# Second gather stage in pairs of node tiles, with a map from slot to token in place of rows scattered to slots

## The chip, the cores and the metric

One core of a Trainium2 chip runs the kernel. Its engines work side by side: TensorE (PE, with its weight loads as PEld), VectorE (DVE), ScalarE (ACT), GpSimd (POOL) and SyncE (SP). Each has its own list of instructions and goes through it in order; they wait for one another by semaphores. SP and ACT issue plain DMA transfers; POOL issues the indirect ones, which gather or scatter rows by a list of indices. The metric is the device time of one execution in microseconds (us), lower is better.

## The reference

A graph of 12,500 nodes with 256 features goes through an attention layer over its edges, a dense mixture of eight experts, a mean layer over the edges, and a routed mixture of eight experts. Each of the four adds to x what it makes of a normalized x. The last two are those that the change touches:

```python
summed = segment_sum(x[src], dst, num_segments=n)
deg = segment_sum(ones_like(src), dst, num_segments=n)
agg = summed / maximum(deg, 1.0)[:, None]
out = concatenate([x, agg], axis=-1) @ weight
out = out / norm(out, axis=-1, keepdims=True) + bias
...
probs = softmax(x @ gate_w + gate_b)
idx = argmax(probs, axis=-1)
pos = (cumsum(one_hot, axis=0) * one_hot).sum(-1) - 1
kept = pos < C
buf = zeros((E, C, D)).at[idx, pos_safe].set(x, mode='drop')
ybuf = einsum('ecf,efd->ecd', relu(einsum('ecd,edf->ecf', buf, w1) + b1), w2) + b2
y = nan_to_num(ybuf[idx, pos_g] * (prb * kept)[:, None])
```

There are 212,500 edges, sorted by destination, about 17 for a node. A token's slot is its expert and its place in that expert's list, in the order of tokens; a token past the capacity C is dropped.

## The kernel before

The nodes form 98 tiles of 128, the edges tiles of 128 as well. After the preparation and the attention layer (`prepare` to `attend_mix`, which takes two node tiles a turn of its loop), `mean_route` goes through the node tiles one by one, and `experts` through the slots of each expert in chunks of 256 rows.

In `mean_route` a node tile n needs 16 edge tiles, and then "mini" pieces of two more, in an inner loop of a length read from a table (one piece for each tile here: 196 gathers of two for 98 tiles). The work of a tile is spread over the engines:

- SP stages the source and destination numbers of the next tile's edges (L1832), loads the tile's own rows XL and X2 (L1843, L1844) and stages the minis (L1850).
- POOL gathers 128 rows of 256 numbers for each edge tile (L1869): 16 of them, and two for the mini. After the twelfth it scatters the finished rows XR of tile n-2 to their slots in `buf` (L1876); each row has normalized x, x, the probability and the token's number. For that it waits for `slot_ok`.
- DVE writes for each edge tile the 128 by 128 matrix S that says which edge belongs to which node (L1915), and finishes the tile before: mean (L1948 to L1950), norm by a root of eight short steps (L1939 to L1943), new x (L1961), layer norm (L1964 to L1970), and, behind the mini loop, the logits (L1977) up to the slot (L1998).
- PE adds S times rows into one sum (L2040, each product in two passes), and between these sums turns the mean (L2048), projects it (L2057), turns the normalized rows (L2064), makes the logits (L2071) and the position in the expert's list (L2077, L2078).
- ACT copies what PE turned (L2129, L2139), squares (L2132), and takes the exponentials (L2142).

Two buffers by the tile's parity hold rows and S. SP stages tile n+1 when PE has used up tile n-1 (`used`). So the next gathers follow from POOL's own list, from the staging, and from the slot of tile n-2 ahead of the scatter. `hold` (L505) marks that a wait is over.

In `experts` SP loads XN, the chunk's normalized rows (L2250), as soon as the chunk before is turned, and XB, their x, probability and token (L2253). PE turns XN (L2364), multiplies (L2375, L2386); DVE finishes the outputs YR of the chunk before (L2309 to L2320), and POOL scatters them to `out` by token (L2267) and waits for their landing (L2272). All slots in `buf` that no token holds must have a number out of bounds as their token; for that, SP fills `buf` during `attend_mix` (49 transfers `buf<-empty`).

## Time and profile before

| | us |
|---|---|
| median of 3 runs | 7967.32 |
| lowest, highest | 7941.14, 7985.96 |
| the profiled execution | 7982.08 |
| its span | 7980.4 |

| busy in the span | PE | PEld | DVE | ACT | POOL |
|---|---|---|---|---|---|
| us | 5377.0 | 4750.0 | 4426.4 | 1815.1 | 4111.7 |
| share | 67% | 60% | 55% | 23% | 52% |

Shares of the whole span mix phases with different limits, so the rows below are taken phase by phase. The granted TensorE clock, the mean over the span, was 0.823 of full speed. In a row, "idle before" is the time for which the engine stood still ahead of the instruction, with what ended it; "issue" is time in which it waited for nothing that the profile shows, "remote" a signal that the trace puts on no instruction.

### The profile page before, as it was taken

The numbers are of one execution on the slowest core, as the hardware profiler recorded it, in microseconds if no ns is written. First come the engines' busy times: TensorE is split into PE (matmuls) and PEld (weight loads), VectorE is DVE, ScalarE is ACT, GpSimd is POOL, SyncE is SP. The second block draws the span as 40 slices with busy tenths as digits, with TensorE's granted clock in tenths as the row PEclk, the third lists the DMA queues.
The fourth block names the chain that finished last, engine by engine and source line by source line (L and its number), as shares of the span: only waits on it lengthen the run. The fifth ranks groups of instructions, "written<-read, shape, count | busy, mean of one in ns | idle before, by whom it ended". The sixth has DMA issues, their size and how long they took to land. (4 is left out here: it accounts for less than half of the span.)

```text
span 7980.4 us, 122116 instructions
## 1 busy us (share of the span) xinstructions
PE 5377.0 (67%) x32110; PEld 4750.0 (60%) x32111; DVE 4426.4 (55%) x11426; ACT 1815.1 (23%) x4248; POOL 4111.7 (52%) x4036
## 2 busy tenths in 40 slices
PE   5259988899898888898864444444444444444787
PEld 4248888788788888888863333333333333333787
DVE  6347777777777777777743333333333333333666
ACT  3103333333333333333330000000000000000454
POOL 1455555556555655565525555555555555554111
PEclk9569999999999999999986666767766666766899
DMA  7544444444444554444423333333333333332221
GB/s 211 143 112 130 127 126 129 126 120 130 129 117 128 135 132 120 128 132 116 127 57 94 95 92 93 92 93 92 92 90 92 87 85 85 86 86 73 97 86 47
DMA packets 655808, 863.86 MB, mean 108 GB/s; under 512 B 284222, under 2 KB 464144, under 8 KB 654754
## 3 DMA queue, kind: packets, MB, share of 16 engines
q0 software_dynamic: 183296, 501.40, 23.4%
q1 hardware_dynamic: 441004, 321.15, 14.7%
q10 hardware_dynamic: 31094, 35.88, 1.3%
q8 instruction: 250, 4.10, 0.2%
q14 instruction: 164, 1.34, 0.1%
HBM read 753.54 MB, written 155.36 MB: 114 GB/s over the span
## 5 line engine op out<-in xcount | busy, mean ns | idle before, releaser
L1258 POOL DMA_INDIRECT m_ring<-tab_a,m_src x1764 | 1957.6, 1110 | 1401.8 <-DMA m_dstb<-dst_p 840.6
L1869 POOL DMA_INDIRECT eb_rows<-tab_b,eb_src x1568 | 1542.2, 984 | 483.2 <-issue 477.4
L2040 PE MATMUL eb_acc<-eb_rows,eb_S 128*128 128x257 f32 x3528 | 1132.0, 473 | 487.5 <-issue 248.1
L2040 PEld LDWEIGHTS eb_acc<-eb_rows,eb_S 128*128 128x128 f32 x3528 | 803.7, 239 | 685.1 <-issue 549.3
L1555 PE MATMUL m_acc<-m_V,m_S 128*128 128x264 f32 x3528 | 918.4, 407 | 14.1 <-issue 13.7
L1555 PEld LDWEIGHTS m_acc<-m_V,m_S 128*128 128x128 f32 x3528 | 683.7, 203 | 127.1 <-issue 21.6
L2077 PE MATMUL r_ps_c<-roh,tri 128*128 128x8 bf16 x98 | 16.3, 166 | 1070.8 <-issue 638.8
L538 DVE TENSOR_TENSOR mh_low<-mh_full,mh_high 128x512 fp32r<-128x512 f32 x784 | 542.3, 692 | 336.6 <-ACT mh_full L1683 267.6
L1670 ACT ACTIVATE mh_full<-m_ps,bn_b,bn_s 128x256 f32<-128x256 f32 x784 | 399.9, 561 | 1196.1 <-DVE mh_low L538 560.6
L1683 ACT ACTIVATE mh_high<-m_ps,bn_b,bn_s 128x256 fp32r<-128x256 f32 x784 | 441.5, 563 | 989.3 <-PE m_ps L550 522.7
L2077 PEld LDWEIGHTS r_ps_c<-roh,tri 128*128 128x128 bf16 x98 | 10.2, 104 | 1094.2 <-issue 1094.2
L1977 DVE TENSOR_TENSOR rlg<-r_ps_l,rgb 128x8 f32<-128x8 f32 x98 | 16.3, 166 | 1064.2 <-remote 1017.6
L1341 DVE TENSOR_TENSOR m_V<-m_ring,m_V 128x1280 f32<-128x1280 f32 (+1 forms) x392 | 532.7, 1359 | 60.9 <-issue 5.4
L1876 POOL DMA_INDIRECT buf<-rXR,rslot_i x98 | 106.1, 1083 | 835.1 <-DVE rslot_i L1998 633.3
L550 PE MATMUL m_ps<-mh_low,mW_high 128*128 128x256 f32 x1568 | 358.0, 309 | 253.3 <-issue 193.6
L1540 PEld LDWEIGHTS m_psE<-q,m_ST 128*128 128x128 f32 x3528 | 455.3, 199 | 105.3 <-issue 99.4
L1540 PE MATMUL m_psE<-q,m_ST 128*128 (+1 forms) x3528 | 447.1, 259 | 87.8 <-DVE m_ST L1306 54.5
L1306 DVE TENSOR_SCALAR m_ST<-m_dstb,m_col 128x640 f32<-128x640 int32 (+1 forms) x392 | 406.9, 1038 | 130.9 <-issue 89.0
L1454 DVE SCALAR_TENSOR_TENSOR macc<-m_psY,mwg,macc 128x256 f32<-128x256 f32 x784 | 341.4, 477 | 240.1 <-remote 187.2
L1683 ACT ACTIVATE mh_full<-m_ps,bn_b,bn_s 128x256 f32<-128x256 f32 x784 | 440.9, 562 | 0.0
L550 PEld LDWEIGHTS m_ps<-mh_low,mW_high 128*128 128x128 f32 x1568 | 254.5, 201 | 296.0 <-issue 295.3
L550 PE MATMUL m_ps<-mXT_low,mW_high 128*128 128x256 f32 x1568 | 377.9, 323 | 30.3 <-issue 29.5
(347 smaller groups left out, 11662.8 us busy)
## 6 DMA issues: line engine op xcount, KB each, us to landing
m_dstb<-dst_p SPq DMA_DIRECT2D x196, 320.0 KB
m_dstb<-dst_p SPq DMA_DIRECT2D x196, 256.0 KB
buf<-empty SPq DMA_DIRECT2D x49, 771.0 KB
m_ring<-tab_a,m_src POOLq DMA_INDIRECT x1764
eb_rows<-tab_b,eb_src POOLq DMA_INDIRECT x1568
xw_stage<-in_L_ffn_w_dram ACTq DMA_DIRECT2D x16, 1024.0 KB
over<-b_blank SPq DMA_DIRECT2D x9, 1452.0 KB
mOV<-over SPq DMA_DIRECT2D x49, 264.0 KB
```

The source lines that it names most:

```text
L538: return nc.vector.tensor_tensor(low, full, high.bitcast(FP32), SUB)
L550: last = nc.tensor.matmul(out, x[i], y[j], start=n == 0, stop=n == len(steps) - 1)
L1258: gp.indirect_dma_start(out=ring[:, j, :], out_offset=None, in_=scratch["tab_a"], in_offset=bass.IndirectOffsetOnAxis(ap=src[:, j:j + 1], ...
L1306: nc.vector.tensor_scalar(ST[s.side][:, 0:s.size, :], dstb[s.side][:, 0:s.size * P].rearrange("q (p c) -> q c p", c=s.size), node_col[s.pa ...
L1341: nc.vector.tensor_tensor(to[:, 0:size, 0:D].rearrange("p t (h o) -> p t h o", h=H), got[:, :, 0:D].rearrange("p t (h o) -> p t h o", h=H) ...
L1454: nc.vector.scalar_tensor_tensor(acc[p][:, j, :], psY[:, j * D:(j + 1) * D], wg[p][:, j, e:e + 1], acc[p][:, j, :], MUL, ADD).then_inc(y_o ...
L1540: last_i = nc.tensor.matmul(psE[s.side][:, j * 16:j * 16 + 2 * H], ST[s.side][:, j, :], k["q"][:, bass.ds(s.n, 1), :].rearrange("p x c -> ...
L1555: last_i = nc.tensor.matmul(ps_acc[s.par][:, 0:NA], S[:, s.first + j, :], V[s.side][:, j, :], start=s.first + j == 0, stop=s.first + j == ...
L1670: ins = nc.scalar.activation(hf1[:, m, :], ps1[:, m * T2:(m + 1) * T2], ACT.Relu, bias=bn_b[0][:, c:c + 1], scale=bn_s[0][:, c:c + 1])
L1683: ins = nc.scalar.activation(part[:, m, :], ps2[:, m * T2:(m + 1) * T2], ACT.Relu, bias=bn_b[1][:, c:c + 1], scale=bn_s[1][:, c:c + 1])
L1869: gp.indirect_dma_start(out=rows_[par][:, to, 0:D], out_offset=None, in_=scratch["tab_b"], in_offset=bass.IndirectOffsetOnAxis(ap=index[:, ...
L2040: return nc.tensor.matmul(ps_acc[par][:, 0:NR], S[par][:, j, :], rows_[par][:, j, :], start=start, stop=False)
```

## The change

`mean_route` now takes two node tiles at a time, 49 pairs q. Nearly every step of DVE, ACT and PE works on both: the short steps of DVE are of 2 or 16 numbers a row and no more of 1 or 8, so there are 53 counted steps for a pair and before 35 for a tile; a root has 11 steps where it had 8. A tile always has 18 edge tiles; the inner mini loops are gone. Tiles with more are in a list, run through once at the start (`excess`; an empty list runs one dummy piece), and their rest is stored and added by DVE (`collect`).

The rows of a tile are no more scattered to slots. SP stores them in the order of tokens (`keep`, to xl2 and x3p). In their place DVE makes, for each tile, two 128 by 128 one-hots, of the slot's row and of its column times the token's number plus one, and PE adds their products into a map of all slots (`enter`). At the end DVE turns the map into two tables: `get`, the token of each slot (0 if none), and `put`, the same with a number out of bounds where there is none. `experts` has POOL gather the rows of a chunk by `get` (XN from xl2, then `got` from x3p, copied to XB) and scatter the outputs by `put`. The fills of `buf` are gone, and so are SP's loads of XN and XB.

SP stages pair q+1 when PE has summed pair q-1, all four of its halves. The order of waits on SP in a turn is: load of pair q, staging of q+1, keeping of q-1.

On POOL, in the loop of `mean_route`, this stood for one node tile before (`eb_rows` are the gathered rows, `buf` the slots, `visits` the table of the mini's length):

```order
L1869 DMA eb_rows<-tab_b,eb_src 128x256 x12
L1876 DMA buf<-rXR,rslot_i 18816x514
L1869 DMA eb_rows<-tab_b,eb_src 128x256 x4
L1798 TENSOR_LOAD visits
L1798 ISA x2
L1799 UNCONDITIONAL_BRANCH
L1800 ISA
L1869 DMA eb_rows<-tab_b,eb_src_m 128x256 x2
```

A pair is now one row of 36 gathers (`L1902 DMA eb_rows<-tab_b,eb_src 128x256 x36`) behind one wait: the scatter, its wait and the loop inside are gone.

On PE, for one node tile before (`eb_acc` is the sum, `r_ps_g` the turned mean, `r_ps_o` the projection, `r_ps_t` the turned rows, `r_ps_l` the logits, `r_ps_c` the position):

```order
L2077 MATMUL r_ps_c<-roh,tri 128x8
L2078 MATMUL r_ps_c<-rbefore,ones 128x8
L2040 MATMUL eb_acc<-eb_rows,eb_S 128x257 x4
L2048 MATMUL r_ps_g<-ident,rXL 128x128 x2
L2048 MATMUL r_ps_g<-ident,rG 128x128 x2
L2040 MATMUL eb_acc<-eb_rows,eb_S 128x257 x4
L2057 MATMUL r_ps_o<-rWn,rGT 128x256 x4
L2040 MATMUL eb_acc<-eb_rows,eb_S 128x257 x8
L2064 MATMUL r_ps_t<-ident,rXR 128x128 x2
```

and now for a pair, from the projection on (`r_ps_map` is the map):

```order
L2184 MATMUL r_ps_o<-rWn,rGT 128x256 x8
L2162 MATMUL eb_acc<-eb_rows,eb_S 128x257 x9
L2192 MATMUL r_ps_t<-ident,rXR 128x128 x4
L2201 MATMUL r_ps_l<-rWg,rxT 128x8 x4
L2162 MATMUL eb_acc<-eb_rows,eb_S 128x257 x9
L2209 MATMUL r_ps_l<-roh,tri 128x8
L2210 MATMUL r_ps_l<-rbefore,ones 128x8
L2211 MATMUL r_ps_l<-roh,tri 128x8
L2212 MATMUL r_ps_l<-roh,ones 128x8
L2213 MATMUL r_ps_l<-rbefore,ones 128x8
L2162 MATMUL eb_acc<-eb_rows,eb_S 128x257 x9
L2220 MATMUL r_ps_map<-rin_col,rin_place 128x128 x2
```

The last nine products of the pair's sum stand behind the map's. The position of a pair stands in the same turn as its logits, where a tile's stood one turn later.

On POOL in `experts`, a chunk was the two scatters of L2267 and their wait; now it is:

```order
L2389 COPY xget<-get 128x2
L2394 DMA xXN<-xl,xget 128x256 x2
L2394 DMA xgot<-x3p,xget 128x257 x2
L2401 DMA out_dram<-xYR,xtok 12500x256 x2
L2404 ISA
L2413 ISA
L2413 COPY xput<-put 128x2
L2420 ISA
L2420 COPY xXB<-xgot 128x514
```

XN and XB came from SP before; the gathers for the next chunk now stand behind the send of this one and its landing.

The core of the diff:

```diff
-                    if e == 6:
-                        sp.dma_start(scratch["buf"][bass.ds(q.n * (FILL * P), FILL * P), :].rearrange("(t p) f -> p t f", p=P),
-                                     scratch["empty"].rearrange("p (x f) -> p x f", x=1).to_broadcast([P, FILL, XW])).then_inc(filled, 16)
...
+            def stage(q):
+                if has(q, 2):
+                    sp.wait_ge(summed, q.n * 4 - 4)
+                    hold(sp, passed)
+                for j in pair:
+                    e0 = sp.value_load(k["visits"][0:1, bass.ds(q.n * 2 + j, 1)], min_val=0, max_val=ET * P)
+                    for to, name in ((src_s, "src_p"), (dst_s, "dst_p")):
+                        sp.dma_start(to[q.par][:, j, :], scratch[name][bass.ds(e0, WT * P)].rearrange("(p c) -> p c", c=WT))\
+                            .then_inc(staged[q.par], 16)
...
+            def keep(q):
+
+                sp.wait_ge(oh_ok, q.n + 1)
+                hold(sp, passed)
+                sp.dma_start(rows(scratch["xl2"], q), XR[q.par][:, :, 0:D]).then_inc(kept[q.par], 16)
+                sp.dma_start(rows(scratch["x3p"], q), XR[q.par][:, :, D:XW]).then_inc(kept[q.par], 16)
...
+            def body(q):
+                load(q)
+                if has(q, 1) and not last(q):
+                    stage(q.next())
+                if has(q, 1):
+                    keep(q.prev())
+            groups(sp, body)
...
-                gp.indirect_dma_start(out=scratch["buf"], out_offset=bass.IndirectOffsetOnAxis(ap=slot_i[par][:, 0:1], axis=0),
-                                      in_=XR[par][:, :], in_offset=None,
-                                      bounds_check=NX * SLOTS - 1, oob_is_err=False).then_inc(sent[par], 16)
...
+            def body(q):
+                gp.wait_ge(staged[q.par], q.half * 64 + 64)
                 hold(gp, passed)
...
-                    if c == 2 and has(n, 2):
-                        scatter(n - 2, half - 1, par)
...
+                gather(q, 0)
+                if not has(q, 1):
+                    excess(gp, "r_pool", nothing, piece, nothing)
+                gather(q, 1)
+            groups(gp, body)
...
+            def collect(q, j):
+
+                v.wait_ge(summed, q.n * 4 + 2 * (j + 1))
+                hold(v, passed)
+                v.wait_ge(g_in[q.par], q.half * 48 + 48)
+                hold(v, passed)
+                nc.vector.tensor_tensor(M[q.par][:, j, :], ps_acc[j][:, 0:NR], M[q.par][:, j, :], ADD).then_inc(M_ok, 1)
...
+                step(nc.vector.tensor_scalar(col_i[:, :], slot[:, :], 1.0 / P, 0.5 / P - 0.5, MUL, ADD))
+                step(nc.vector.tensor_copy(col[:, :], col_i[:, :]))
+                step(nc.vector.scalar_tensor_tensor(place[:, :], col[:, :], -float(P), slot[:, :], MUL, ADD))
+                if has(q, 1):
+                    v.wait_ge(mapped, n)
+                    hold(v, passed)
+                v.wait_ge(tok_ok, n + 4)
+                hold(v, passed)
+                for j in pair:
+                    step(nc.vector.tensor_scalar(in_place[:, j, :], k["iota"][:, :], place[:, j:j + 1], None, ALU.is_equal))
+                    step(nc.vector.tensor_scalar(in_col[:, j, :], k["iota"][:, :], col[:, j:j + 1], tok[:, j:j + 1], ALU.is_equal, MUL))
+                v.sem_inc(slot_ok, 1)
...
+            def body(q):
+                part = finish(q.prev()) if has(q, 1) else iter((0, 0, 0, 0))
+                if has(q, 1):
+                    collect(q.prev(), 1)
+                next(part)
+                if not last(q):
+                    build(q.next(), 0)
+                next(part)
+                if not last(q):
+                    build(q.next(), 1)
+                next(part)
+                collect(q, 0)
+                next(part)
+            groups(v, body)
...
+            def enter(q):
+
+                pe.wait_ge(slot_ok, q.n + 1)
+                hold(pe, passed)
+                for j in pair:
+                    last_i = nc.tensor.matmul(ps_map[:, 0:P], in_place[:, j, :], in_col[:, j, :], start=False, stop=False)
+                last_i.then_inc(mapped, 1)
...
+            def body(q):
+                if has(q, 1):
+                    turn_mean(q.prev())
+                    project(q.prev())
+                sum_up(q, 0, 0)
+                if has(q, 1):
+                    turn(q.prev())
+                    router(q.prev())
+                sum_up(q, 0, 1)
+                if has(q, 1):
+                    position(q.prev())
+                sum_up(q, 1, 0)
+                if has(q, 1):
+                    enter(q.prev())
+                sum_up(q, 1, 1)
...
-            def chunk(g, row, e, par, first):
-                sp.wait_ge(T_ok, g + 1)
-                sp.dma_start(XN[:, :, :], rows(row)[:, :, 0:D]).then_inc(n_in, 16)
...
+            def fetch(g, col):
+
+                gp.wait_ge(T_ok, g + 1)
+                hold(gp, passed)
+                gp.tensor_copy(get[:, :], k["get"][:, bass.ds(col, CT)]).then_inc(get_ok, 1)
+                gp.wait_ge(get_ok, g + 1)
+                hold(gp, passed)
+                for to, of, done in ((XN, "xl2", n_in), (got, "x3p", got_in)):
+                    for j in range(CT):
+                        gp.indirect_dma_start(out=to[:, j, :], out_offset=None, in_=scratch[of],
+                                              in_offset=bass.IndirectOffsetOnAxis(ap=get[:, j:j + 1], axis=0)).then_inc(done, 16)
+
+            def send(g):
...
+            def chunk(g, col, e, par, first):
+                fetch(g, col)
+                send(g)
+                gp.wait_ge(r_free, g + 1)
+                hold(gp, passed)
+                gp.tensor_copy(put[:, bass.ds(g % 2, 1), :].rearrange("p x t -> p (x t)"), k["put"][:, bass.ds(col, CT)]).then_inc(put_ok, 1)
+                gp.wait_ge(n_in, g * (16 * CT) + 16 * CT)
+                hold(gp, passed)
+                gp.wait_ge(got_in, g * (16 * CT) + 16 * CT)
+                hold(gp, passed)
+                gp.wait_ge(put_ok, g + 1)
+                hold(gp, passed)
+                gp.tensor_copy(XB[:, bass.ds(g % 2, 1), :, :].rearrange("p x t f -> p (x t) f"), got[:, :, :]).then_inc(r_in, 1)
+                gp.wait_ge(r_in, g + 2)
+                hold(gp, passed)
```

## Rows read from the trace of the kernel before

**Rows 1.** Windows: stretch, its length, busy us of PE, PEld, DVE, ACT, POOL; clock

```profile
420.00:4157.00 3737.00, 3258.53 (x22055) 2996.99 (x22055) 2708.12 (x5357) 1252.20 (x2646) 2080.11 (x1967) 0.93 0.47 123
4157.00:7380.00 3223.00, 1477.05 (x5587) 1157.82 (x5587) 1131.82 (x4707) 178.86 (x588) 1833.74 (x1862) 0.69 0.32 89
7410.00:7980.00 570.00, 482.02 (x3700) 463.82 (x3700) 383.32 (x806) 290.70 (x694) 74.74 (x76) 0.95 0.22 70
```

**Rows 2.** Groups by line, 3000 us of mean_route: busy, mean ns, idle before

```profile
L1876 POOL DMA_INDIRECT buf<-rXR,rslot_i x92 | 99.7, 1084 | 770.6 <-DVE rslot_i L1998 569.0 <-issue 201.6
```

**Rows 3.** Waits in the same 3000 us: total, times, longest

```profile
DVE rlg L1977 <- remote: 1004.4, 90, 15.8
POOL buf L1876 <- DVE rslot_i L1998: 569.0, 72, 8.4
```

**Rows 4.** Timeline of one node tile: start, us, engine, line, operation, idle before

```profile
5802.72 0.16 DVE L1948 TENSOR_SCALAR rrd<-eb_acc 128x1 f32<-128x1 f32 x1 [0.56 <-issue]
5804.98 1.27 POOL L1876 DMA_INDIRECT buf<-rXR,rslot_i  x1 [10.15 <-issue]
5809.33 1.90 PE L2040 MATMUL eb_acc<-eb_rows,eb_S 128*128 128x257 f32 x8
5818.66 0.51 PE L2071 MATMUL r_ps_l<-rWg,rxT 128*128 128x8 f32 x4
5828.06 0.95 POOL L1869 DMA_INDIRECT eb_rows<-tab_b,eb_src  x1 [0.30 <-issue]
5831.61 0.17 DVE L1977 TENSOR_TENSOR rlg<-r_ps_l,rgb 128x8 f32<-128x8 f32 x1 [14.05 <-remote]
5834.52 3.77 PE L2040 MATMUL eb_acc<-eb_rows,eb_S 128*128 128x257 f32 x8
5836.67 1.04 POOL L1876 DMA_INDIRECT buf<-rXR,rslot_i  x1 [7.66 <-DVE rslot_i L1998]
5838.94 2.61 PE L2040 MATMUL eb_acc<-eb_rows,eb_S 128*128 128x257 f32 x8
```

**Rows 5.** Timeline at mean_route's start, up to the end of the first gathers

```profile
4157.77 0.34 SPq L1832 DMA_DIRECT2D eb_src<-src_p  x1
4158.21 0.39 SPq L1832 DMA_DIRECT2D eb_dst<-dst_p  x1
4159.93 0.38 SPq L1832 DMA_DIRECT2D eb_dst<-dst_p  x1
4161.70 1.10 POOL L1869 DMA_INDIRECT eb_rows<-tab_b,eb_src  x1 [5.82 <-DMA eb_dst<-dst_p]
4188.74 0.27 PE L2109 MATMUL eb_acc<-zeros 128*128 128x257 bf16 x1
4203.96 0.95 POOL L1869 DMA_INDIRECT eb_rows<-tab_b,eb_src  x1 [0.30 <-issue]
4204.73 0.16 DVE L1948 TENSOR_SCALAR rrd<-eb_acc 128x1 f32<-128x1 f32 x1 [37.82 <-remote]
```

**Rows 6.** Timeline of the second node tile, where the logits came early

```profile
4213.37 0.95 POOL L1869 DMA_INDIRECT eb_rows<-tab_b,eb_src_m  x1 [8.46 <-DMA eb_dst_m<-dst_p]
4224.20 0.17 DVE L1977 TENSOR_TENSOR rlg<-r_ps_l,rgb 128x8 f32<-128x8 f32 x1 [3.00 <-issue]
```

**Rows 7.** Window after a long wait of PE; PEclk is its clock

```profile
5834.00:5838.00 4.00, 3.67 (x10) 2.88 (x11) 2.89 (x13) 0.00 (x0) 1.04 (x1) 0.50 0.02 0
```

**Rows 8.** Timeline of one chunk in experts, and line 2272's waits for landed rows

```profile
7538.53 0.69 DVE L2320 TENSOR_TENSOR xYR<-xC,xXB 128x512 f32<-128x512 f32 x1
7540.10 0.98 POOL L2267 DMA_INDIRECT out_dram<-xYR,xtok  x1 [11.32 <-DVE xYR L2320]
7550.19 0.60 PE L2364 MATMUL x_ps_t<-ident,xXN 128*128 128x128 f32 x4
L2272 POOLq EVENT_SEMAPHORE  x4: 17/17/17, 7544.5 to 7585.3; - x4
```

**Rows 9.** Page, DMA issues: queue, count, KB each

```profile
buf<-empty SPq DMA_DIRECT2D x49, 771.0 KB
```

More of the change, by code:

```diff
@@ new lines, in after @@
+            def after(it, n):
+                sp.wait_ge(o_U_ok, it + 2)
+                hold(sp, passed)
+                sp.dma_start(scratch["over"][bass.ds(n * P, P), 0:NR], o_U[:, :]).then_inc(o_kept, 16)
+                sp.wait_ge(o_kept, it * 16 + 16)
+                hold(sp, passed)
+            excess(sp, "r_sp", nothing, piece, after)
+            def body(q):
[4 more added lines that the diff above has]
+                    keep(q.prev())
@@ L2018, in _, with before @@
-            tiles(v, "r_dve", tile)
-            for _ in finish(NT - 1, NT // 2 - 1, 1):
-                pass
+            for j in pair:
+                build(Group(0, 0, 0), j)
+            v.wait_ge(w_in, 64)
+            v.wait_ge(tok_ok, 3)
+            v.wait_ge(o_node_ok, 1)
+            def before(it, n):
+                nc.vector.tensor_tensor(o_nodes[:, :], k["iota"][:, :],
+                                        o_node[:, bass.ds(n, 1)].to_broadcast([P, P]), ADD).then_inc(o_nodes_ok, 1)
+                v.wait_ge(o_nodes_ok, it + 1)
+                hold(v, passed)
@@ new lines, in _, with sum_up @@
+            excess(pe, "r_pe", before, piece, after)
+            def sum_up(q, j, c):
+                pe.wait_ge(gathered[q.par][j][c], q.half * (16 * HW) + 16 * HW)
+                pe.wait_ge(S_ok, q.n * 4 + (2 * j + c + 1))
+                if c == 0 and has(q, 1):
+                    pe.wait_ge(M_ok, q.n * 2 + (j - 1))
+                hold(pe, passed)
+                for t in range(c * HW, (c + 1) * HW):
+                    last_i = nc.tensor.matmul(ps_acc[j][:, 0:NR], S[q.par][j][:, t, :], rows_[q.par][j][:, t, :],
+                                              start=t == 0, stop=t == WT - 1)
+                last_i.then_inc(summed, 1)
@@ L2120, in _ @@
+            groups(pe, body)
+            turn_mean(end)
+            project(end)
+            turn(end)
+            router(end)
+            position(end)
+            enter(end)
+            nc.tensor.matmul(ps_map[:, 0:P], k["zeros"][:, 0:P], k["zeros"][:, 0:P], start=False, stop=True).then_inc(maps_ok, 1)
+            nc.tensor.matmul(ps_l[0:1, TO:TO + NX], ones[:, 0:1], before_[Q % 2][:, :], start=True, stop=True).then_inc(tot_ps, 1)
         @block.scalar
         def _(s):
-            s.sem_inc(acc_free, 2)
```

674 lines of the change are left out of this document (348 added, 326 removed).

## The prediction

> **What bounds the kernel now.** I read the windows by phase first. In attend_mix PE is busy 3258.5 of 3737 us at a clock of 0.93; mean_route takes 3223 us, in which PE is busy 1477 us and POOL 1834 us at a clock of 0.69; experts is bound by PE again, 482 of 570 us [rows 1]. The change lies in mean_route, where no engine is full, so I looked there for what ends each wait. The groups by line give its pace: 92 scatters of line 1876 in 3000 us, so 32.6 us a node tile and 65.2 us for two [rows 2]. The waits give the reason: POOL waits at that scatter for the slot (L1998), and ahead of the slot DVE waits 90 times, 11.2 us each, for the router's logits, 1004 of the 3000 us [rows 3].
>
> The timeline of one tile shows what this wait is [rows 4]. DVE starts the tile's chain (means, projection, norm, router) at 5802.72. POOL's scatter at 5804.98 begins an unbroken run of gathers, one every 0.95 + 0.30 = 1.25 us, up to 5829.01. PE has finished the router by 5819.17, but DVE starts on the logits only at 5831.61, 2.6 us after the last gather. So the logits are not late because PE is: PE's signal reaches DVE when the gathers stop. Then 5.1 us pass to the next scatter. A tile is 24.0 us of gathers, 2.6 us after them, 5.1 us of routing: 31.7 us.
>
> Two other places bear on this. The phase begins with an unbroken run of 4161.70 to 4204.91 us, as two tiles are ready at once. PE closes the first tile's sum at 4189.01; DVE starts on it at 4204.73, with the end of the run [rows 5]. Against it, in the second tile a run started at 4213.37 and the logits were taken at 4224.20, 10.8 us into it, with no delay [rows 6]. What is signalled early in a run passes (10.8 us: yes; 14.2 us in the tile above: no), what comes later waits for the run's end. I do not know the mechanism.
>
> **The change, part by part.** The sum is made against the profiled execution, 7982 us; the median of the runs shown is 7967 us, so 15 us come off at the end.
>
> *POOL loses its wait.* The scatter and its wait for the slot (569 + 202 us of the idle time ahead of L1876 in 3000 us [rows 2]) go. A pair is 36 gathers in one run, 36 x 1.25 = 45.0 us, against 2 x 24.0. If nothing else bound, a pair would take 45 us and not 65.2.
>
> *What POOL waits for instead.* Gathers of pair q wait for its staged edge numbers, and SP stages them when PE has summed pair q-2. PE closes that sum behind enter, the product that writes the map, and this waits for the slots of pair q-3. So a run cannot begin before one whole chain of a pair has ended since the run before it was released. The period of a pair is therefore the longer of 45 us and the chain from one closed sum to the next. Behind POOL's new wait is nothing but gathers; behind PE's wait for the one-hots stands only the last half of a sum, but staging and POOL wait for it.
>
> *That chain, with the rows.* (a) Staging: four loads with their register work took 4157.77 to 4160.31, 2.5 us, and from the end of the load it waited for to the first gather 3.1 us passed [rows 5]: 5.6 us. (b) Where the logits fall in the run: now the chain reaches the router's end 16.4 us after its start [rows 4]. For a pair, four more transposes, eight more projection products, a second square, second norm steps and six more root steps add about 4 to 6 us by the durations of such steps, so the logits are ready some 21 us after the chain's start, 15 to 16 us into the run, later than the 14.2 us that did not pass. So I expect them to wait for the run's end: 45.0 us from its start, and 2.6 us. (c) From the logits on: now 2.9 us pass to PE's next sum (5831.61 to 5834.52); a pair has three more such steps and three more position products, 0.9 us: 3.8. Then PE sums 9 edge tiles, 18 rows of the trace, at the clock it has after a long wait: the granted clock is 0.50, half speed, from 5834 to 5838 [rows 7]; 8 rows took 3.77, the next 8 took 2.61, and at full speed 8 take 1.90 [rows 4], so 18 rows take 3.8 + 2.6 + 0.5 = 6.9 us. DVE's collect, slot and one-hots (some 15 short steps, about 3.5 us) lie beside it. Then enter, 0.6 us, and the other 18 rows at full speed, 4.3 us. Together 15.6 us.
>
> A pair: 5.6 + 45.0 + 2.6 + 15.6 = 68.8 us, against 65.2 now. POOL's two waits of 8.4 us ([rows 2], over 92) do go, but the slow part of routing, staging and summing, which now overlaps the gathers, comes behind them. 49 x 3.6 = +176 us. The bounds: at full clock throughout, 18 rows take 4.3 us and the pair 66; with staging in 4 us, 64.5. Where PE's signal for the turned rows, some 2 us ahead of the logits, is late as well, the router and another half sum come behind the run, and the pair takes 72 to 73. If signals passed at once, the chain would take some 37 us (16.4 + 5 to the router's end, 15.6 from the logits on), and the 45 us of gathers would bind. So 45 to 73, and I take 68.8 because the start of the phase has a run of nearly this length (43.2 us), and there the signal came at its end [rows 5].
>
> The Trainium skill, "SBUF — State Buffer", section "Who interferes with whom", names a shared pair of ports for DVE and GpSimd alone, and none that PE or a DMA shares with an engine. By that rule a run of gathers would hold PE up nowhere, and the pair would take 45 us (the first rival below); the waits of 11.2 us in the trace [rows 3] do not agree with it.
>
> *Ends of the phase.* The list of full tiles is run through once, with one dummy piece between the first 18 gathers and the rest, and the last pair's chain is longer than a tile's: +10 us, 0 to 40.
>
> *Experts.* XN comes by two POOL gathers behind the send and its landing, no more by SP. Now YR is ready at 7539.22, the send starts 0.9 us later, its rows land at 7544.5, and the next chunk's transposes want XN at 7550.19, 11.0 us after YR [rows 8]. After: 0.9 + 4.4, three small copies with their waits (no row; I take 1 to 2 us), and two gathers that land as the sends do, 4.4: 11.2 us. Late by 0.2 us, between 0 and 2; with 38 chunks (76 sends [rows 1]) that is +10 us, 0 to 75.
>
> *attend_mix* loses 49 fills of 771 KB [rows 9]. PE is the bound there [rows 1] and hides them: -5 us, -40 to 0.
>
> Sum: 7982 + 176 + 10 + 10 - 5 = 8173; less 15: **8160 us**, +2.4%.
>
> **The rivals.** *Gathers bind (faster).* If the late signals come from something that goes with the change, such as the inner loops of two edge tiles with their register loads, which DVE enters shortly before its logits and which go away, nothing is late and the pair takes 45 to 47 us: 49 x -19 = -930, some 7050 us. For it: I know no mechanism, and a run's age and DVE's place in its loop go together in every tile. Against: in rows 5 DVE waited at another line and was held too. *In between (faster).* Signals pass slowly, and the routing gets through part of the 32 us for which it would wait: 52 to 62 us a pair, 7330 to 7820. Against: none of the 90 waits of rows 3 looks like it in the tile shown. *No difference.* The costs of (a) and (c) are at their lower ends and the pair stays at 64 to 66: 7930 to 8030. *Experts wait for POOL.* At the upper end, 75 us on top of any of these. *Later still.* 72 to 73 us a pair: 8320 to 8400; part of the forecast's own range.
>
> **How the numbers follow.** My forecast (66 to 73 us a pair) has a chance of 0.55, no difference 0.12, in between 0.18, gathers bind 0.15. The forecast's own range is 8020 to 8400. For 8 in 10 the range reaches down into the in-between case: 7330 to 8400 leaves out the gathers' case and little above. A run of this kernel tells about 0.5%, 40 us, from no change. Slower by more than that: 0.53 from the forecast and 0.03 from no difference, 0.56. Within it: 0.02 from the forecast, 0.07 from no difference and 0.02 from in between, 0.11. Faster: 0.02, 0.16 and 0.15, 0.33.
>
> **What would show it.** Right: gathers in runs of 36, 45 us each, with POOL idle 20 to 28 us between them; L2026 (logits) starting 2 to 3 us behind each run with some 30 us of waiting ahead of it; a clock of 0.5 in the half sum behind L2210. Wrong: logits within a run; POOL idle under 10 us a pair; the phase under 3000 us. The step that would make it wrong is (b), that a run holds up PE's signal whatever the rest of the program does. In experts, L2364's wait for XN shows the last term.

## The result and the profile after

The changed kernel took 8226 us (median of 10 runs, 8197 to 8261), the kernel before 7970 us beside it (10 runs): 1.032 of the time before, 95% interval 1.030 to 1.035. The forecast was 8160 us.

The profiled execution of the changed kernel took 8232.5 us. Its windows by phase, with the columns of [rows 1]:

```profile
420.00:4205.00 3785.00, 3277.04 (x22055) 3008.30 (x22055) 2705.88 (x5347) 1252.30 (x2646) 2070.86 (x1965) 0.92 0.43 111
4205.00:7590.00 3385.00, 1694.06 (x5736) 1286.26 (x5736) 946.86 (x3397) 133.81 (x392) 1729.55 (x1771) 0.69 0.33 92
7590.00:8231.00 641.00, 487.58 (x3711) 463.32 (x3711) 408.98 (x828) 296.76 (x702) 286.84 (x342) 0.92 0.24 72
```

Against [rows 1], `mean_route` is 162 us longer (3385 for 3223) although DVE has less to do in it (947 for 1132 us) and POOL too (1730 for 1834). `experts` took 641 us where the stretch from 7380 us to the end was 600 before, and `attend_mix` 3785 for 3737. The three differences make up the 250 us between the two profiled executions.

The groups by line and the waits, taken over 3000 us of `mean_route` (4300 to 7300), answer to [rows 2, 3]. The group of POOL's gathers (busy, mean ns, idle before):

```profile
L1902 POOL DMA_INDIRECT eb_rows<-tab_b,eb_src x1586 | 1553.5, 979 | 1447.8 <-DMA eb_dst<-dst_p 978.1 <-issue 469.7
```

DVE's longest waits (total, times, longest):

```profile
DVE eb_sum L1960 <- DMA xg<-in_x_dram: 832.3, 42, 66.7
DVE rlg L2026 <- remote: 410.2, 37, 15.8
DVE eb_sum L1960 <- PE eb_acc L2162: 355.6, 46, 22.0
```

POOL's 770.6 us of waiting at the scatter are gone, and 978 us of waiting for staged edge numbers have come, some 22 us ahead of each of 44 runs. DVE's wait for the logits has shrunk from 1004 to 410 us (and 78 more put down to "issue"); in its place it waits 1188 us at L1960, `collect`, for a tile's sum. (The transfer `xg` that the first of these rows names was over long before; what came late is PE's count of finished sums.)

The timeline of one pair shows the order of events (start, duration, engine, line, operation, idle before). Its run of 36 gathers goes from 5823.44 to 5869.36 us:

```profile
5823.44 1.52 POOL L1902 DMA_INDIRECT eb_rows<-tab_b,eb_src  x1 [23.02 <-DMA eb_dst<-dst_p]
...
5838.85 1.09 PE L2192 MATMUL r_ps_t<-ident,rXR 128*128 128x128 f32 x4 [7.21 <-DVE rXR L2021]
5840.78 1.85 PE L2201 MATMUL r_ps_l<-rWg,rxT 128*128 128x8 f32 x8 [0.85 <-issue]
...
5855.77 0.17 DVE L2026 TENSOR_TENSOR rlg<-r_ps_l,rgb 128x16 f32<-128x16 f32 x1 [12.23 <-remote]
...
5858.85 4.86 PE L2162 MATMUL eb_acc<-eb_rows,eb_S 128*128 128x257 f32 x11
5859.80 0.71 SPq L1846 DMA_DIRECT2D xl<-rXR  x1
5863.31 0.70 SPq L1847 DMA_DIRECT2D x3p<-rXR  x1
5865.45 0.38 PE L2162 MATMUL eb_acc<-eb_rows,eb_S 128*128 128x257 f32 x1 [1.74 <-issue]
5868.24 0.59 PE L2162 MATMUL eb_acc<-eb_rows,eb_S 128*128 128x257 f32 x1 [2.41 <-issue]
5868.42 0.94 POOL L1902 DMA_INDIRECT eb_rows<-tab_b,eb_src  x1 [0.30 <-issue]
5871.05 0.59 PE L2162 MATMUL eb_acc<-eb_rows,eb_S 128*128 128x257 f32 x1 [2.22 <-issue]
5873.84 2.37 PE L2162 MATMUL eb_acc<-eb_rows,eb_S 128*128 128x257 f32 x4 [2.20 <-issue]
5874.90 0.43 DVE L1960 TENSOR_TENSOR eb_sum<-eb_acc,eb_sum 128x257 f32<-128x257 f32 x1 [16.45 <-DMA xg<-in_x_dram]
...
5879.39 1.20 PE L2220 MATMUL r_ps_map<-rin_col,rin_place 128*128 128x128 f32 x4 [3.19 <-DVEq L2065]
5880.38 5.75 PE L2162 MATMUL eb_acc<-eb_rows,eb_S 128*128 128x257 f32 x18
5886.39 0.42 DVE L1960 TENSOR_TENSOR eb_sum<-eb_acc,eb_sum 128x257 f32<-128x257 f32 x1 [7.20 <-PE eb_acc L2162]
5887.00 0.34 SPq L1831 DMA_DIRECT2D eb_src<-src_p  x1
5891.66 1.52 POOL L1902 DMA_INDIRECT eb_rows<-tab_b,eb_src  x1 [22.29 <-DMA eb_dst<-dst_p]
```

Read it from the top. PE ends the router at 5842.63, 19.2 us into the run; DVE takes the logits at 5855.77, 13 us later, but still 13.6 us ahead of the run's end. DVE and PE then work at their usual pace for some 5 us. From 5863 on they do not: single products of a sum whose operands have long been there come 2.8 us apart (5865.45, 5868.24, 5871.05, 5873.84), with nothing that PE waits for. SP is slowed too. It needs a register move ahead of each of its two transfers of `keep`; the move for the first (L1846) takes 0.03 us, the move for the second (L1847), which comes later in the run, 0.70 (4300 to 7300; min, median and max in ns):

```profile
L1846 SPq MOVE xl<-rXR x42: 29/29/29, 4490.4 to 7287.9; - x42
L1847 SPq MOVE x3p<-rXR x42: 690/701/730, 4494.3 to 7290.7; - x42
```

This slow stretch goes on for 5 us behind the last gather. Only then is the first tile's sum complete and collected (5874.90); slots and one-hots, the map's product, the last half sum and the staging follow one another, and POOL starts again at 5891.66. Over the 39 pairs from the ninth on the trace gives these medians (lowest to highest):

| per pair | us |
|---|---|
| period | 68.3 (68.1 to 68.5) |
| run of gathers, start of the first to end of the last | 45.9 (45.3 to 46.5) |
| logits taken, after the run's start | 31.0 (24.0 to 35.8) |
| first tile's collect, after the run's end | 6.0 (5.1 to 6.7) |
| POOL idle between two runs | 22.4 (21.7 to 23.0) |

### The profile page after: what moved, and what is told of

It is laid out like the page before. It is cut to its first block and busy times, and to the rows that moved or that the text cites. A ratio compares the mean times of both kernels' runs of the same rounds, so it can differ in the third digit from the quotient of the medians.

```text
span 8230.8 us, 113978 instructions
## 1 busy us (share of the span) xinstructions
PE 5616.9 (68%) x32265; PEld 4888.3 (59%) x32266; DVE 4258.3 (52%) x10113; ACT 1771.9 (22%) x4052; POOL 4210.2 (51%) x4207
## 5 line engine op out<-in xcount | busy, mean ns | idle before, releaser
L1902 POOL DMA_INDIRECT eb_rows<-tab_b,eb_src x1764 | 1727.0, 979 | 1572.1 <-DMA eb_dst<-dst_p 1049.4
L2162 PE MATMUL eb_acc<-eb_rows,eb_S 128*128 128x257 f32 x3528 | 1187.4, 490 | 530.3 <-issue 527.5
L2162 PEld LDWEIGHTS eb_acc<-eb_rows,eb_S 128*128 128x128 f32 x3528 | 873.6, 253 | 775.3 <-issue 618.0
L1960 DVE TENSOR_TENSOR eb_sum<-eb_acc,eb_sum 128x257 f32<-128x257 f32 x98 | 41.8, 426 | 1312.7 <-DMA xg<-in_x_dram 898.2
L2259 ACT COPY rGT<-r_ps_g 128x512 f32<-128x512 f32 x98 | 53.5, 587 | 1791.5 <-PE r_ps_g L2173 1791.2
L1938 DVE TENSOR_TENSOR eb_S<-eb_nodes,eb_dst 128x1152 f32<-128x1152 f32 x196 | 257.6, 1355 | 218.8 <-DMA eb_dst<-dst_p 123.7
L536 PE MATMUL m_psY<-mWo_low,mh_high 128*128 128x256 f32 x1568 | 357.5, 309 | 15.1 <-issue 12.0
```

Of the source, the lines that this page charges most:

```text
L536: last = nc.tensor.matmul(out, x[i], y[j], start=n == 0, stop=n == len(steps) - 1)
L1902: gp.indirect_dma_start(out=rows_[q.par][j][:, t, 0:D], out_offset=None, in_=scratch["tab_b"], in_offset=bass.IndirectOffsetOnAxis(ap=src_ ...
L2162: last_i = nc.tensor.matmul(ps_acc[j][:, 0:NR], S[q.par][j][:, t, :], rows_[q.par][j][:, t, :], start=t == 0, stop=t == WT - 1)
```

## The experiments

*Theory 1:* a long unbroken run of gathers holds up the other engines' signals and, late in it, their instructions, and the end of the pair's chain waits for the run's end. *Theory 2:* the chain of a pair's steps is as long as the period by itself. *Theory 3:* traffic, the bytes that land, is what holds the others up. *Theory 4:* the hold-up comes from something that the change brings. (The first expectation below gives the number 3 to another theory, that the gathers and what follows them simply add up.) Periods and phase lengths below are read from each run's own trace; `mean_route` is taken from the first of its gathers to the last (3296 us in the changed kernel, 3181 before). The experiments ran in four groups, each on another chip: the kernel before took 7967 and 7975 us beside the first and third groups and 7809 and 7821 us beside the other two. So times go by the ratio to the kernel before in the same group; a length of a phase set against that of another group's run has the chips' difference in it. Why the chips differ stays open.

**A rest after every ninth gather**

```diff
                             .then_inc(gathered[q.par][j][c], 16)
+                    if not (j == 1 and c == 1):
+                        gp.wait_ge(gathered[q.par][j][c], q.half * (16 * HW) + 16 * HW)
+                        hold(gp, passed)
```

> The changed kernel, but POOL waits after the 9th, 18th and 27th gather of a pair until they have landed, so that no run is longer than 9 gathers (11 us). All 36 gathers stay, and three pauses of some 2 to 3 us come to them. Theory 1 (a long unbroken run of gathers holds up the signals and instructions of the other engines, and the pair's tail waits for its end): the pauses let them pass, the tail goes beside the gathers, POOL binds with 45 + 3 x 2.5 = 52 us and the staging, so 53 to 58 us a pair against 68.3 now, and the kernel takes 8226 - 49 x 10 to 15 = 7490 to 7740 us. Theory 2 (the chain of a pair's steps binds by its own length and the gathers only lie beside it): the pauses are hidden, 68 us a pair, 8200 to 8250 us. Theory 3 (neither; POOL's gathers and what follows them are simply added up): 7.5 us more a pair, 8550 to 8600 us.

It took 7553 us, 0.949 of the kernel before (0.944 to 0.954): the same gathers plus three pauses, and 8% less time than the changed kernel. The period is 53.9 us, `mean_route` 2650 us. POOL now stands idle nowhere but in the pauses: 36 x 1.25 = 45 us, three pauses of 2.3 us each, and some gathers that take longer. A pause, a router and the logits behind it, from its timeline:

```profile
5499.78 1.85 PE L2204 MATMUL r_ps_l<-rWg,rxT 128*128 128x8 f32 x8 [0.85 <-ACT rxT L2276]
5501.77 0.17 DVE L2029 TENSOR_TENSOR rlg<-r_ps_l,rgb 128x16 f32<-128x16 f32 x1 [1.06 <-PE r_ps_l L2204]
...
5514.38 0.94 POOL L1902 DMA_INDIRECT eb_rows<-tab_b,eb_src  x1 [0.30 <-issue]
5517.95 0.94 POOL L1902 DMA_INDIRECT eb_rows<-tab_b,eb_src  x1 [2.62 <-DMA eb_rows<-tab_b,eb_src]
```

The logits start as the router ends; in the changed kernel they came 12 us later. This holds for every pair, as DVE's waits for the router show (4300 to 6800: total, times, longest):

```profile
DVE rlg L2029 <- PE r_ps_l L2204: 48.8, 47, 1.1
```

Theory 1 stands, and theory 2 falls: the chain is no longer than 54 us when the gathers are broken up. That gathers and tail are added up, the theory that the expectation calls the third, falls as well.

**Nine gathers fewer**

```diff
-                for c in pair:
+                for c in pair if j == 0 else (0,):
                     for t in range(c * HW, (c + 1) * HW):
...
```

> The changed kernel without the last 9 of a pair's 36 gathers (their rows stay at one number, so the routing differs); PE's products stay. Theory 1 (the tail waits for the run's end): the run is 11.25 us shorter, the tail of 22 us behind it stays, 57 us a pair, some 7680 us. Theory 2 (the chain of steps binds by its own length): 68 us a pair, no gain. The run's end should again stand some 5 us ahead of DVE's collect of the first tile by theory 1; by theory 2 the collect comes at the same time after the run's start as now, 51 us.

This kernel leaves out a quarter of the gathers, and PE's wait for them, so its results are not those of the reference. 55.4 us a pair, 7601 us in one run: the period fell by 12.9 us for a run that is 11.25 us shorter. POOL's pause between the runs stayed at some 20 us (20.6 as a median). The period follows the run, as theory 1 has it.

**Half the bytes**

```diff
-out=rows_[q.par][j][:, t, 0:D], ... in_=scratch["tab_b"],
+out=rows_[q.par][j][:, t, 0:D // 2], ... in_=scratch["tab_b"].rearrange("n (h d) -> (n h) d", h=2),
...
```

> The changed kernel with gathers of 128 numbers a row in place of 256: as many gathers, instructions and rows, half the bytes (the routing differs, as half of each row is left out). If the hold-up comes from the bytes that land (the traffic), it ends or becomes much shorter: the tail behind the run falls from 22 us to the 12 to 15 us that its steps need, or the signals pass within the run and the pair takes under 55 us. If it comes from the issuing of gathers (POOL's instructions and the descriptors, which are as many), the pair takes 67 to 68.5 us as now, with the first tile's collect 5 us behind the run's end.

This kernel leaves out half of each row, so its results are not those of the reference. Period 68.3 us, logits 30.9 us into the run, collect 5.9 us behind its end: each within 0.1 us of the changed kernel. The time, 8246 us in one run, lies inside the changed kernel's 8197 to 8261. POOL's group over the same 3000 us is nearly the one shown above:

```profile
L1902 POOL DMA_INDIRECT eb_rows<-tab_b,eb_src x1585 | 1552.9, 980 | 1448.3 <-DMA eb_dst<-dst_p 978.5 <-issue 469.9
```

Theory 3 falls. What holds the others up goes with the number of gathers and rows issued, not with their bytes.

**The map's product behind all of the sums**

```diff
-                if has(q, 1):
-                    enter(q.prev())
                 sum_up(q, 1, 1)
+                if has(q, 1):
+                    enter(q.prev())
```

> The changed kernel with one edit: PE sums the last quarter of the pair ahead of the map's product and no more behind it, so that the staging of the next pair no longer waits for slots and one-hots. By theory 1 the tail behind the run is now: 5.3 us to the end of the half sum before, 5.7 us for the last half sum at once behind it, 5.5 us of staging: 16.5 in place of 22.3, 62.5 us a pair, 8226 - 49 x 5.8 = some 7940 us, about the kernel before. If the run's tail holds on longer than I read it (the last sum is held up too), the gain is 2 to 3 us a pair: 8080 to 8130 us. If the slots were not in the way: 8226 us.

8087 us, 1.014 of the kernel before (1.009 to 1.020); 64.7 us a pair as a median; most pairs take 61 to 65 us and 68 to 71 us by turns. That is about half of what the arithmetic gave. The time lies in the range of the expectation's second case, but not for its reason, as the last sum below runs without a break (36 rows in 9.68 us). The timeline of one pair, whose run lasted from 5618.63 to 5665.2, shows where the rest went:

```profile
5644.54 1.09 PE L2192 MATMUL r_ps_t<-ident,rXR 128*128 128x128 f32 x4 [13.88 <-remote]
5656.45 1.85 PE L2201 MATMUL r_ps_l<-rWg,rxT 128*128 128x8 f32 x8 [10.82 <-ACT rxT L2273]
...
5673.31 0.17 PE L2209 MATMUL r_ps_l<-roh,tri 128*128 128x8 bf16 x1 [8.52 <-DVE roh L2040]
5673.56 9.68 PE L2162 MATMUL eb_acc<-eb_rows,eb_S 128*128 128x257 f32 x36
```

The turn of the rows, which took place 15 us into each run, now comes 26 us into this one, the router 38 us, and the routing ends 8 us behind the run. The hold-up has no fixed victim: shorten the chain at its end, and an earlier link is caught, in this kernel in about every second pair.

**The kernel before, with rests**

```diff
                         fetch(j, par, j, src_s[par], gathered[par][c])
+                    if c % 2 == 1:
+                        gp.wait_ge(gathered[par][c], half * (16 * MW) + 16 * MW)
+                        hold(gp, passed)
```

> The kernel before with pauses: POOL waits after the 8th and the 16th gather of a node tile until they have landed (the scatter stays behind the 12th); nothing else is changed. Theory 1 (runs hold up the other engines, in this kernel too): the 11.2 us wait for the logits goes, the tile becomes 18 gathers of 1.25, a scatter of 1.3, two pauses of 2.4 and the mini's staging, 28 to 30 us in place of 32.6: 7967 - 98 x 2.6 to 4.6 = 7520 to 7710 us. Then the change itself (pairs, no scatter), paused alike, is worth 7553 against this. Theory 4 (the hold-up belongs to something of the change, so that only the changed kernel gains from pauses): 98 x 4.8 us are added, some 8440 us.

7638 us, 0.979 of the kernel before (0.976 to 0.982), 171 us less on the same chip; a node tile takes 29.5 us, `mean_route` 2898 us. (The 3181 us of the kernel before come from the slower chip, so the 283 us between them are not all the rests'.) POOL's wait at the scatter (770.6 us over 92 scatters in [rows 2]) is gone, here over 2600 us:

```profile
L1876 POOL DMA_INDIRECT buf<-rXR,rslot_i x88 | 89.2, 1013 | 26.8 <-issue 26.8
```

SP's register move ahead of a load that both kernels have shows the same, in the kernel before and in the run with rests (ns):

```profile
L1843 SPq MOVE rXL<-tab_b x80: 15/700/728, 4324.2 to 6898.0; - x80
L1843 SPq MOVE rXL<-tab_b x88: 2/29/709, 4309.2 to 6882.7; - x88
```

The median falls from 0.70 to 0.03 us; the longest does not, so a little of the hold-up is left. Theory 4 falls: the hold-up was there before the change, and rests all but cure it in both kernels. With rests in both, the change's own arrangement is the better one: 0.949 of the kernel before against 0.979, and 53.9 us a pair against 59.1.

**Other lengths of run, and other pauses**

```diff
+                        if j * WT + t + 1 in (12, 24):     # another run: in (18,)
+                            gp.wait_ge(gathered[q.par][j][c], q.half * (16 * HW) + 16 * (t + 1 - c * HW))
+                            hold(gp, passed)
```

> The changed kernel with pauses after the 12th and the 24th gather of a pair (runs of 12, 15 us) in place of three after every 9th. If POOL binds with pauses at 53.9 us a pair and a run of 15 us holds up nothing yet: one pause of 2.4 us fewer, 51.5 us a pair, 7553 - 118 = 7435 us. If the hold-up begins at 12 to 14 us, as the trace of the kernel before showed, something of the chain is late in each run and the gain is lost: 7500 to 7650 us.

> The changed kernel with one pause, after the 18th gather of a pair (runs of 22.5 us, as in the kernel before). By the hold-up with an onset at 12 to 14 us, signals of the second half of each run wait for its end: 55 to 63 us a pair, 7600 to 7960 us. If only runs much longer than 22 us hold up: 49 to 50 us a pair, 7300 to 7350 us.

```diff
...
+                    if not (j == 1 and c == 1):
+                        for i in range(4):                  # another run: range(1)
+                            gp.tensor_copy(idle[i][:, :], still[:, :]).then_inc(idled, 1)
+                            gp.wait_ge(idled, q.n * 12 + (j * 8 + c * 4 + i + 1))
+                            hold(gp, passed)
```

> The changed kernel with three pauses in a pair's gathers as in the run with rests after every 9th, but POOL does not wait for the landing: it makes four copies of 128 by 514 numbers inside its own memory, some 2.7 us, and goes on. If it is the stream of issued gathers that holds up the others (a pause of any kind lets them pass): 54 us a pair, 7530 to 7600 us. If POOL must stand idle or the gathers must have landed: near 68.3 + up to 8 us a pair, 8200 to 8600 us.

> The run with POOL's own copies after every 9th gather, but one copy of some 0.9 us in place of four (3.45 us). If any break in the run lets the others' signals pass at once: 45 + 3 x 0.9 + 1.5 = 49 to 50 us a pair, mean_route 2420 us between first and last gather. If what holds the others up has piled up in the run and needs its time to go (it went on for 5 us behind a run of 45 us), 0.9 us after 11 us of gathers is too short in the later groups: 56 to 68 us a pair, 2750 to 3300 us.

| longest run, pause | period, median | pairs far above it | `mean_route` | kernel | before, same chip |
|---|---|---|---|---|---|
| 36 gathers | 68.3 | none | 3296 | 8226 | 7970 |
| 18, until landed | 57.3 | 11 of 48 at 63 to 70 | 2890 | 7714 (one run) | 7809 |
| 12, until landed | 52.3 | 18 of 48 at 55 to 69 | 2674 | 7504, 0.962 (0.959 to 0.965) | 7809 |
| 9, until landed | 53.9 | none over 55.4 after the first | 2650 | 7553, 0.949 (0.944 to 0.954) | 7967 |
| 9, four copies, 3.5 us | 57.2 | none over 58 after the first | 2806 | 7621 (one run) | 7809 |
| 9, one copy, 1.1 us | 57.7 | 8 of 48 at 61 to 72 | 2879 | 7756 (one run) | 7975 |

Runs of 12 are already too long for some pairs, and what a pause fewer gives is lost again. With four copies POOL had work in the pause, as its group shows (464 copies of 0.62 us), and the logits were never late (DVE waited for the router 1.1 us at most); the period is POOL's own list, 45 us, three pauses of 3.5 us and some gathers that take longer, since a copy and its wait took 0.87 us and not the 0.68 that I had assumed:

```profile
L1911 POOL COPY idle<-still 128x514 f32<-128x514 f32 x464 | 288.9, 623 | 57.8 <-POOL idle L1911 29.5 <-issue 27.9
```

So POOL need not stand idle or wait for landings; a break in the stream of gathers is enough, and it must be long enough: with 1.1 us after every 11 us POOL's own list is some 49 us, yet a pair took 57.7 and some 68. Whether the rows must have landed these runs do not tell: a rest until they have took 2.3 us, so by the end of 3.5 us they had, and by the end of 1.1 us they had not. All this fits something that piles up during a run and drains in the breaks, as does the slow stretch of 5 us behind the 45 us of a full run. What it is that piles up no run shows. Every execution on record comes with its own recorded span and clock, so it is not shown either whether that recording has a part in it.

**The experts' phase**

From the first turn of XN to the last (37 chunks lie between) `experts` took 555 us before and 603 after. One chunk of the changed kernel, from its outputs YR to the next turn:

```profile
8107.49 0.69 DVE L2482 TENSOR_TENSOR xYR<-xC,xXB 128x512 f32<-128x512 f32 x1
8109.11 1.02 POOL L2401 DMA_INDIRECT out_dram<-xYR,xtok  x1 [2.06 <-DVE xYR L2482]
8113.34 0.18 POOL L2413 COPY xput<-put  x1 [1.91 <-DMA out_dram<-xYR,xtok]
8113.77 0.62 POOL L2420 COPY xXB<-xgot 128x514 f32 x1 [0.25 <-POOL xput L2413]
8115.06 0.31 POOL L2389 COPY xget<-get 128x2 int32 x1 [0.67 <-POOL xXB L2420]
```

The sends have landed at 8112.9, the gathers of XN follow at 8116.25 and the turn at 8120.61: 12.4 us behind YR, where [rows 8] had 11.0. Two runs move POOL's small copies out of this stretch. In the first, the landing of the sends is awaited behind the copies of put and XB; in the second, the copy of XB comes behind the gathers of XN (the copy of put stayed where it was, against what the expectation says).

In outline:

```diff
 # first: in a chunk
                 send(g)                      # without its wait
                 ...                          # copies of put and XB
+                landed(g)
 # second: the list of a chunk
+                gathers(g, col)   # get, XN from xl2, XB from got, got from x3p
                 send(g)           # with its wait
                 ...               # copy of put
```

> The run with a rest after every 9th gather, and in the experts' phase POOL's wait for the landing of the sends moved behind its copies of put and XB (these no longer stand between the landing and the next chunk's gathers). If the 1.3 us by which a chunk is longer than before (37 chunks, 48 us; 604 to 614 us from the first to the last turn of XN against 555) are these copies: the copies of 1.5 us lie under the landing, PE's wait for XN goes, 555 to 570 us from the first turn to the last. If it is the gathers themselves (two or four POOL instructions more a chunk): 600 us as now. mean_route unchanged at 53.9 us a pair.

> The run with a rest after every 9th gather (604 to 614 us in experts from the first turn of XN to the last, 555 before the change), with POOL's list in a chunk rearranged: the gathers of XN come right behind the landing of the sends and one small copy, the copy of XB and the put-table's copy no longer stand between. If POOL's chain from the outputs YR over sends, landing, copies and gathers to XN is what makes a chunk longer (12.4 us where 11.0 are there): 1.4 to 2 us less in it, 555 to 570 us, and the kernel takes some 45 us less than the run with rests alone, 0.943 to 0.945 of the kernel before. In the run where the copies were put beside the landing instead, half of PE's wait for XN went, but another wait grew; if that is so here too (POOL's copies or gathers slow DVE's or PE's steps), 590 to 600 us.

The first: 598 us from turn to turn, 7515 us, 0.943 of the kernel before (0.940 to 0.946). The second: 584 us, 7430 us, 0.950 (0.948 to 0.953; on the chip where the kernel before took 7821). Neither came down to the 555 to 570 us expected. The changed kernel and the eight runs that leave this phase as it is lie between 597 and 614 us, so the first is no gain that can be told from scatter, and the second is 13 to 30 us below them. In the first YR to turn fell to 12.0 us as a median (12.9 in the changed kernel), but YR came 3.8 us behind the turn and not 2.0; in the second it is 12.3 and 2.4. So POOL's chain is part of the 48 us, 13 to 30 us of it by the second run; the rest stays open. Both versions are faster than either kernel of this case.

The last run put the map's product last, with a rest after every twelfth gather and the first edit of the experts' phase:

> The run with rests after the 12th and 24th gather, with the map's product behind all of the sums, and the experts' edit as in the run beside it. With a rest after every 12th most pairs took 52 us and every third 56 or 69, as a link of the chain was caught late. If it is the end of the chain (slots and one-hots, for which the last quarter and so the staging waits) that is caught, all pairs take 51 to 52.5 us: mean_route 2520 us between first and last gather in place of 2674. If an earlier link is caught (turned rows, logits), the long pairs stay: 2620 to 2700 us.

It missed both: `mean_route` took 2826 us (7742 us, 0.965, 0.956 to 0.973), with pairs from 50 to 76 us. Two arrangements that were each better than the changed kernel gave a longer `mean_route` together than the rest alone (2826 for 2674 us, on two chips); the ratios, 0.965 and 0.962, do not tell them apart. I have no account of this beyond the moving victim above.

## Why the prediction was right, and where it was not

- *POOL loses its wait, a pair is one run of 36 gathers.* Right: 45.9 us from the first start to the last gather's end, 0.9 more than forecast; the wait for the slot is gone.
- *The period is the run and a tail behind it, because staging waits for the sum.* Right in kind. That the size agrees so well, 68.3 us against 68.8, is in part luck, as (b) and (c) show.
- *(a) Staging, 5.6 us.* Right: from the end of the last half sum (5886.13) to the first gather (5891.66) 5.5 us.
- *(b) The logits wait for the run's end.* This step failed, and with it the forecast met one of its own signs of being wrong, logits within a run. They were taken 24 to 36 us into the run, 6 to 16 us after the router's end (12 as a median) and 10 to 22 us ahead of the run's end; what waited for the end was a later link, the first tile's sum. PE ended the router 19.2 us into the run, not 15 to 16. For the kernel before the reading was sound, and not from one tile only: in 94 of its 98 tiles the logits were taken 0.3 to 3.3 us behind the end of a run, though PE had ended the router anywhere from 13.5 to 24.9 us after the run's start, so that the signal was 2.6 to 13.8 us late. But these runs lasted 24.0 to 24.4 us, and in the 39 pairs of the changed kernel no logits passed before 24 us either: the old runs could not show what happens in a longer one, and I carried their end over to it. What lets the signal pass within a long run stays open. The bound "10.8 us passes, 14.2 us does not" fell for the signal from DVE to PE: the turned rows came 15 us into each run, 0.1 to 1.5 us behind DVE's last step.
- *(c) 2.6 us behind the run and 15.6 from the logits on.* The sum held because its terms missed in opposite directions. The routing and the position, which I put behind the run, were over before its end. In their place the hold-up lasts 5 to 6 us behind the run, not 2.6, and slots and one-hots (4.5 us), which I put beside a half sum, lie in the chain. The last half sum took 5.75 us for 18 rows, not 4.3 at full speed, as the clock below shows. From the run's end to the closed sum: 16.8 us measured, 18.2 forecast.
- *Ends of the phase, +10.* The size is right, 162 us less 49 x 3.06 (68.26 less 65.2) are +12, but by luck: from the first gather to the last the phase grew by 115 us only, as the first two pairs took 49 and 64 us, and from there to the first turn of XN by 44 (102 us for 58).
- *Experts, +10 (0 to 75).* The mechanism was there (PE waited 1.0 us a chunk for XN, 31 us over 31 chunks), but the term was too small: +48 from turn to turn, 41 by the windows above. Of the chain's pieces the copies with their waits, for which there was no row, took 3.4 us and not 1 to 2; send, landing and gathers were within 0.6 us of what [rows 8] gave.
- *attend_mix, -5.* Not settled. The sum of PE in it lasted 3589 us in the profile before and 3641 after. With the same `attend_mix` as the changed kernel it lasted 3600 to 3652 us in the seven runs on the two slower chips, but 3516 to 3573 in the four on the two quicker ones, where the kernel before, with rests in `mean_route`, had 3530. The chip moves it as much as the 48 us in the windows, and there is one profile of the kernel before to each kind of chip.
- *The sum.* Of 8173 us the profiled execution (8232.5) is 60 us away: `mean_route` came 24 us lower than forecast, `experts` 31 and `attend_mix` 53 higher.
- *The rivals.* "Gathers bind" asked that the late signals go with the change; they did not, and no run reached its 45 to 47 us: with breaks in the run the best medians are 52 to 54 us, which is the size of the rival "in between". The same 36 gathers took 57.3 us a pair in two runs of 18 and 53.9 in four of 9; the change made one run of them, and that took 68.3. That is where the expected gain went.

Windows of the changed kernel at the half sum behind the position and at the last half sum (columns of [rows 1]; the last lasts from 5880.38 to 5886.13):

```profile
5858.00:5863.00 5.00, 4.39 (x15) 3.57 (x16) 0.39 (x3) 0.00 (x0) 3.78 (x5) 0.50 0.62 188
5875.00:5880.00 5.00, 1.81 (x6) 1.02 (x6) 3.16 (x15) 0.00 (x0) 0.00 (x0) 0.50 0.20 50
5880.00:5885.00 5.00, 5.00 (x17) 4.13 (x17) 0.00 (x0) 0.00 (x0) 0.00 (x0) 0.62 0.00 0
```

The granted clock stood at 0.50, the lower of its two levels (1.2 GHz), while PE mostly waited, and rose within the last half sum: 0.62 is the mean of a window with its first 4.6 us. The half sum behind the position (L2213) had the 0.50 that was forecast for it, but it ran beside the gathers; it was the last half sum's low clock that lengthened the pair, and that one had been put at full speed.

The Trainium skill, "SBUF — State Buffer", section "Who interferes with whom", has DVE and GpSimd share a port pair and a DMA contend with no engine for the memory. The runs agree on the bytes: halving them changed nothing. By that rule a run of gathers would hold up neither PE nor SP; here PE's products stood 2.8 us apart and SP's register moves took 0.70 us, and the measurement decides.

## What to carry to other kernels

Before merging two stretches of indirect transfers into one, look in the trace for signals that arrive as a run of them ends: a longer run can then cost more than the merged waits give, as it did here. A rest in the run, here 2.3 us after every 9 gathers, is cheap to try and was worth 8%; one of 1.1 us was too short, and runs of 12 too long for some pairs. Where a shared delay is at work, shortening the chain's end moves the delay to another link, so test the cause (break the run) ahead of the order of the work.

## What the runs showed of the hardware that I had not expected

- The hold-up reaches instructions, not only signals: PE's products came 2.8 us apart with all operands there, and SP's register moves took 0.70 us in place of 0.03, both up to 5 us behind the last gather.
- In the kernel before, the end of a run let DVE's logits pass (0.3 to 3.3 us behind it in 94 of 98 tiles); in the changed kernel they passed within the run, 24 to 36 us from its start in the 39 pairs.
- It does not depend on bytes: gathers of 512 and of 1024 bytes a row gave the same 68.3 us a pair.
- The loop of the changed kernel loads instructions over and over; the loop before had no such row. Over 1400 us of `mean_route` (queue, kind: packets, MB, share of the DMA engines):

```profile
q14 instruction: 47, 0.39, 0.1%
```

  That is five loads for every two pairs. The Trainium skill, "Runtime: NRT & Kernel Launch", section "Instruction fetch mechanics", says that a taken branch out of the fetched window forces a load; a longer loop body agrees with that. They cost nothing here that can be seen: four of the five fall between the same two runs, and the periods of the 39 pairs agree within 0.4 us. Nor are they the hold-up: the kernel before had it without them, and the run with a rest after every ninth gather has 65 of them in 1400 us without it.
